# One step more of product buffers in an expert loop, and a reordered front, in a one-core attention and MoE kernel

### Which function is being tuned?

```python
y = layernorm(x)
Q, K = relu(y @ Wq.T + bq) * decay, relu(y @ Wk.T + bk) * decay
V = y @ Wv.T + bv                                  # per head
att = (Q @ (K.T @ V)) / (Q @ K.sum(0) + 1e-6) @ Wo.T + bo
x1 = x + layernorm(att)
z = layernorm(x1)
comb = normalized top-8 of softmax(z @ gate_w.T)   # 512 x 32, zeros elsewhere
glu = silu(z @ gate_proj[e]) * (z @ up_proj[e])    # for every expert e
out = x1 + layernorm(sum_e comb[:, e] * (glu @ down_proj[e]))
```

### What was edited?

Steps 2 and 3 write silu and the product into four tiles of `y_sb` (`early_glu`) instead of into `glu`. Their silu runs on ScalarE without waiting for the low halves of steps 0 and 1, and VectorE takes their product with up ahead of the weights too. On TensorE gate and up of step 4 come behind the first down product instead of behind the third, and down product 3 ahead of gate and up 5. In front, the second query product goes to bank 6 instead of bank 3 and no longer waits for the four biased key tiles, and the turn of batch 1 waits for `q_scaled`; the first turned half is copied in two pieces; the turn of tiles 3 and 2 moves ahead of the products with `wL`; the turn of the attention rows is cut into halves with key and value product 1 of batch 1 between them, and VectorE's order follows.

```diff
@@ -43,6 +43,7 @@
 FRONT, BACK = (0, 1), (2, 3)
 LAST_TILES = (0, 1, 2), (3,)
 SP_STORES, ACT_STORES = (0, 2), (1, 3)
+EARLY = (2, 3)
 ROW_CHUNKS = 3
 TURNED_CHUNKS = CHUNKS - ROW_CHUNKS
 LOWEST = -3e38
@@ -137,6 +138,7 @@
                             for n in (0, 2))
         KV = slice(D_MODEL, QKV)
         lastH, lastL = guH[:, 0, 0:D_MODEL], guL[:, 0, 0:D_MODEL]
+        early_glu = [y_sb[:, 0, n:n + 2].rearrange("p t c -> p (t c)") for n in (0, 2)]
         last_gluH, last_gluL = zH[:, 0, 0, :], zL[:, 0, 0, :]
         moe = att
 
@@ -152,7 +154,7 @@
             return a_bank(b, t if b == 0 else t % 2)
 
         def q_bank(b, m):
-            return a_bank(b, (0, 3)[m] if b == 0 else 2 + m)
+            return a_bank(b, (0, 6)[m] if b == 0 else 2 + m)
 
         def state_bank(b, m):
             return a_bank(b, 1 + m if b == 0 else m)
@@ -228,6 +230,7 @@
         q_scaled = sem("q_scaled")
         yT_psum = sem("yT_psum")
         yH_ready = sem("yH_ready")
+        yH_parts = sem("yH_parts")
         yL_ready = sem("yL_ready")
         q_psum = sem("q_psum")
         q_ready = sem("q_ready")
@@ -278,6 +281,10 @@
         moe_back = sem("moe_back")
         result_ready = sem("result_ready")
 
+        def glu_of(j, s):
+
+            return early_glu[j] if isinstance(s, int) and s in EARLY else glu[:, j, :]
+
         def rows(buf, b):
             return [buf[:, b, t, :] for t in range(TILES)]
 
@@ -396,14 +403,15 @@
             low_gu(3, 1, 3)
             low_dn(1, 1, 1)
             low_gu(4, 0, 4)
+            low_gu(5, 1, 5)
             low_dn(2, 0, 2)
-            low_gu(5, 1, 5)
+            low_gu(6, 0, 6)
             low_dn(3, 1, 3)
             low_dn(4, 0, 4)
-            for s in range(4, 8):
+            inverse_root(LN_ATT1)
+            low_dn(5, 1, 5)
+            for s in range(5, 8):
                 low_gu(s + 2, s % 2, s + 2)
-                if s == 4:
-                    inverse_root(LN_ATT1)
                 if s == 7:
                     inverse_root(LN_X11)
                 low_dn(s + 1, 1 - s % 2, s + 1)
@@ -457,10 +465,10 @@
                         if k == KD - 1 and t == [u for u in tiles if u // 2 == t // 2][-1] if wide else t == TILES - 1:
                             mm.then_inc(psum_sem, 1)
 
-            def turn_rows(b):
+            def turn_rows(b, tiles=range(TILES)):
 
                 read = (1, 1, 3, 3) if WIDE[b] else (1, 1, 2, 3)
-                turn(y_sb, b, 4 * b, [(o_ready, TILES * b + n + 1) for n in read], oT_psum, wide=WIDE[b])
+                turn(y_sb, b, 4 * b, [(o_ready, TILES * b + n + 1) for n in read], oT_psum, tiles, wide=WIDE[b])
 
             def queries(b, parts=range(KD)):
 
@@ -477,8 +485,8 @@
 
             def first_keys_values():
 
-                pe.wait_ge(yH_ready, 1)
                 for k in range(KD):
+                    pe.wait_ge(yH_parts, k + 1)
                     pe.wait_ge(wkvH_ready, k + 1)
                     for t in range(2):
                         product(kv_bank(0, t), zH[:, 0, k, t * P:(t + 1) * P], wH[:, k, KV], k == 0, False)
@@ -486,14 +494,13 @@
                 for t in range(2):
                     for k in range(KD):
                         product(kv_bank(0, t), zL[:, 0, k, t * P:(t + 1) * P], wH[:, k, KV], False, False)
+                turn_first((3, 2))
                 for k in range(KD):
                     pe.wait_ge(wkvL_ready, k + 1)
                     for t in range(2):
                         mm = product(kv_bank(0, t), zH[:, 0, k, t * P:(t + 1) * P], wL[:, k, KV], False, k == KD - 1)
                         if k == KD - 1:
                             mm.then_inc(kv_psum, 1)
-                    if k == 0:
-                        turn_first((3, 2))
 
             def turn_roots():
 
@@ -667,15 +674,16 @@
             keys_values(0, range(2, TILES))
             queries(0, range(1))
             turn_roots()
-            pe.wait_ge(kv_biased, TILES)
             queries(0, range(1, KD))
             states(0)
             pe.wait_ge(roots_ready, 1)
+            pe.wait_ge(q_scaled, KD)
             turn(y_sb, 1, BANK_TURNED_Y, halves(y_front, y_back, 1), yT_psum, wide=True)
             numerators(0)
             keys_values(1, range(1))
-            turn_rows(0)
+            turn_rows(0, FRONT)
             keys_values(1, range(1, 2))
+            turn_rows(0, BACK)
             projection(0, range(TILES))
             keys_values(1, range(2, 3))
             queries(1, range(1))
@@ -695,8 +703,10 @@
             gate_up(0, 0, 2, first_product)
             gate_up(0, 1, 3, first_product)
             down(0, 0, start=True)
+            gate_up(0, 0, 4, first_product)
             down(1, 1)
             down(0, 2)
+            down(1, 3)
 
             def turn_input():
                 pe.wait_ge(att_biased, 2 * TILES)
@@ -705,8 +715,8 @@
             beside = {
                 9: turn_input,
             }
-            for s in range(4, FIRST):
-                gate_up(0, s % 2, s)
+            for s in range(5, FIRST):
+                gate_up(0, s % 2, s, first_product if s == 5 else None)
                 if s == 12:
                     route(1)
                 down((s - 1) % 2, s - 1)
@@ -843,15 +853,15 @@
 
             def silu(j, s):
                 act.wait_ge(gate_psum, s + 1)
-                if not (isinstance(s, int) and s < 2):
-                    act.wait_ge(gluL_ready, s - 1)
-                nc.scalar.activation(glu[:, j, :], bank(BANK_G + j), ACT.Silu).then_inc(silu_ready, 1)
+                if not (isinstance(s, int) and s < 4):
+                    act.wait_ge(gluL_ready, s - 3 if isinstance(s, int) and s < 6 else s - 1)
+                nc.scalar.activation(glu_of(j, s), bank(BANK_G + j), ACT.Silu).then_inc(silu_ready, 1)
 
             def high_glu(j, s):
                 act.wait_ge(glu_ready, s + 1)
                 if not (isinstance(s, int) and s < 2):
                     act.wait_ge(down_psum, s - 1)
-                nc.scalar.copy(gluH[:, j, :], glu[:, j, :]).then_inc(gluH_ready, 1)
+                nc.scalar.copy(gluH[:, j, :], glu_of(j, s)).then_inc(gluH_ready, 1)
 
             def step(j, s, gu=None, dn=None, between=None, middle=None, after=None):
 
@@ -921,7 +931,8 @@
             act.wait_ge(x_mean, 1)
             nc.scalar.activation(y_sb[:, 0, 2, :], x_sb[:, 0, 2, :], ACT.Identity,
                                  bias=shift[:, LN_IN[0], 2:3]).then_inc(y_front, 1)
-            out_turned(zH, 0, BANK_TURNED_Y, yT_psum, yH_ready, wide=True, parts=range(1, 2))
+            act.wait_ge(yT_psum, 2)
+            nc.scalar.copy(half_of(zH, 0, True, 1), turned_half(BANK_TURNED_Y, True, 1)).then_inc(yH_ready, 2)
             act.wait_ge(wq_in, 16)
             nc.scalar.copy(wH[:, :, 0:D_MODEL], w_att[:, :, 0:D_MODEL]).then_inc(wqH_ready, 1)
             act.wait_ge(bq_in, 16)
@@ -961,18 +972,22 @@
             silu(1, 1)
             split_gu(3, 1, 3)
             split_dn(1, 1, 1)
+            silu(0, 2)
             act.wait_ge(ffn_in[1], 16)
             split_gu(4, 0, 4)
             high_glu(0, 0)
+            silu(1, 3)
             high_glu(1, 1)
-            silu(0, 2)
             split_gu(5, 1, 5)
-            silu(1, 3)
             split_dn(2, 0, 2)
             high_glu(0, 2)
+            silu(0, 4)
+            split_gu(6, 0, 6)
             split_dn(3, 1, 3)
             high_glu(1, 3)
             split_dn(4, 0, 4)
+            high_glu(0, 4)
+            split_dn(5, 1, 5)
             between = {
                 6: lambda: center(LN_ATT1, att[:, 1], rows(att, 1), att_back),
                 10: lambda: out_turned(zH, 1, 6, zT_psum, zH_ready),
@@ -1241,7 +1256,7 @@
 
             def low_glu(j, s):
                 dve.wait_ge(gluH_ready, s + 1)
-                nc.vector.tensor_tensor(gluL[:, j, :], glu[:, j, :], gluH[:, j, :], ALU.subtract).then_inc(gluL_ready, 1)
+                nc.vector.tensor_tensor(gluL[:, j, :], glu_of(j, s), gluH[:, j, :], ALU.subtract).then_inc(gluL_ready, 1)
 
             def step(b, g, j, s, between=None):
 
@@ -1260,12 +1275,12 @@
 
                 dve.wait_ge(silu_ready, s + 1)
                 dve.wait_ge(up_psum, s + 1)
-                nc.vector.tensor_tensor(glu[:, j, :], bank(BANK_U + j), glu[:, j, :], ALU.mult).then_inc(first_product, 1)
+                nc.vector.tensor_tensor(glu_of(j, s), bank(BANK_U + j), glu_of(j, s), ALU.mult).then_inc(first_product, 1)
 
             def times_weight(j, s):
                 dve.wait_ge(first_product, s + 1)
                 weights_here(0, s + 1)
-                nc.vector.tensor_tensor(glu[:, j, :], glu[:, j, :], weight_tiles[0][:, s, :], ALU.mult).then_inc(glu_ready, 1)
+                nc.vector.tensor_tensor(glu_of(j, s), glu_of(j, s), weight_tiles[0][:, s, :], ALU.mult).then_inc(glu_ready, 1)
 
             def steps(b, first, last):
 
@@ -1343,8 +1358,11 @@
                                     ALU.subtract).then_inc(y_front, 1)
```

(18 more changed lines are left out.)

### What did one profiled run look like?

One profiled execution on the slowest core, in us unless ns is written; L12 is line 12 of the kernel. 1 busy time (PEld: TensorE's weight loads), 2 busy tenths in 40 slices (PEclk: granted clock), 3 DMA queues, 4 the chain that ended last, 5 costly groups with the idle time before them and its releaser, 6 DMA issues.

```text
span 252.3 us, 3877 instructions
## 1 busy us (share of the span) xinstructions
PE 243.7 (97%) x1175; PEld 201.3 (80%) x1175; DVE 179.5 (71%) x356; ACT 137.5 (54%) x275; POOL 129.7 (51%) x120
## 2 busy tenths in 40 slices
PE   7999999997999999999999999999999999999992
PEld 2787988975888888888888888888888888888792
DVE  3889878788798668586666559976666565666676
ACT  5586761734665564485545445555555555545432
POOL 1812241434657555536566537656564747565522
PEclk9999999999999999999999999999999999999998
DMA  7999910174000000003620000110000000000002
GB/s 218 359 423 425 430 58 3 37 197 109 3 1 0 0 3 0 0 0 93 186 68 0 1 3 0 43 42 0 0 0 0 0 0 0 0 0 0 0 3 83
DMA packets 8405, 17.58 MB, mean 70 GB/s; under 512 B 2504, under 2 KB 5192, under 8 KB 7624
## 3 DMA queue, kind: packets, MB, share of 16 engines
q1 hardware_dynamic: 7816, 16.76, 19.1%
q10 hardware_dynamic: 576, 0.66, 0.8%
HBM read 16.23 MB, written 1.18 MB: 69 GB/s over the span
## 4 chain that ended last, share of the span: by engine, by line
PE 82%; DVE 9%; ACT 3%; DMA 3%; issue 2%; SPq 0%; POOL 0%; DVEq 0%
PE psum L441 48%; PE psum L430 30%; DMA turned<-comb_rows 1%; DMA comb_rows<-comb_turned 1%; PE psum L456 1%; PE psum L631 1%; DVE y_sb L1140 1%; DVE split L1244 1%; DVE zL L1082 1%; DVE glu L1268 1%; ACT turned L815 1%; ACT zH L752 1%; ACT y_sb L764 1%; DVE kv L1100 1%; PE psum L640 1%
## 5 line engine op out<-in xcount | busy, mean ns | idle before, releaser
L362 POOL TENSOR_TENSOR guL<-w_raw,guH 128x512 fp32r<-128x512 f32 x48 | 64.6, 1347 | 79.8 <-ACT guH L828 79.8
L441 PE MATMUL psum<-zH,guH 128*128 128x512 f32 x192 | 75.2, 392 | 0.0
L441 PE MATMUL psum<-zH,guL 128*128 128x512 f32 x192 | 74.8, 389 | 0.0
L430 PE MATMUL psum<-split 128*128 128x512 f32 x270 | 69.2, 391 | 1.3 <-ACT split L854 0.9
L1244 DVE TENSOR_TENSOR split<-glu,split 128x512 fp32r<-128x512 f32 x47 | 47.4, 1009 | 25.5 <-ACT split L854 25.3
L430 PEld LDWEIGHTS psum<-split 128*128 128x128 f32 x270 | 50.3, 188 | 12.7 <-POOL split L366 1.3
L441 PE MATMUL psum<-zL,guH 128*128 128x512 f32 x192 | 59.2, 389 | 0.0
L366 POOL TENSOR_TENSOR split<-w_raw,split 128x256 fp32r<-128x256 f32 x47 | 49.8, 1059 | 16.4 <-ACT split L833 16.4
L828 ACT CAST guH<-w_raw 128x512 fp32r<-128x512 f32 (+1 forms) x48 | 29.8, 621 | 29.3 <-PE psum L441 29.3
L854 ACT CAST split<-glu 128x512 fp32r<-128x512 f32 x47 | 29.2, 621 | 27.3 <-DVE glu L1254 24.3
L441 PEld LDWEIGHTS psum<-zH,guH 128*128 128x128 f32 x192 | 36.0, 188 | 7.8 <-issue 0.5
(11 more groups left out here) (136 smaller groups left out, 213.5 us busy)
## 6 DMA issues: line engine op xcount, KB each, us to landing
w_raw<-in_ffn_w SPq DMA_DIRECT2D x6, 1536.0 KB, 16.6
turned<-comb_rows SPq DMA_DIRECT2D x12, 128.0 KB, 3.1
kv<-comb_rows SPq DMA_DIRECT2D x12, 128.0 KB, 3.0
w_att<-in_w_qkvo SPq DMA_DIRECT2D x3, 256.0 KB, 5.1
x_sb<-in_x SPq DMA_DIRECT2D x3, 256.0 KB, 4.6
out<-att SPq DMA_DIRECT2D x6, 128.0 KB, 1.8
turned<-comb_rows SPq DMA_DIRECT2D x8, 64.0 KB, 2.2
kv<-comb_rows SPq DMA_DIRECT2D x8, 64.0 KB, 2.2
```

The source lines that it names most:

```text
L362: nc.gpsimd.tensor_tensor(guL[:, j, :], w_raw[:, c, 0:GU], guH[:, j, :], ALU.subtract).then_inc(guL_ready, 1)
L430: return nc.tensor.matmul(dst, lhs, rhs, start=start, stop=stop)
L441: mm = nc.tensor.matmul(dst, a, right[second], start=start and n == 0, stop=stop and n == last)
```

### How fast was the old version?

| what | before |
|---|---|
| median of 3 runs | 254.15 us |
| the profiled execution, device time | 254.09 us |
| its span in the profile | 252.3 us |
| TensorE (PE) busy | 243.7 us, 97% |
| PE busy from 0.00 to 16.00 us | 13.78 us |
| PE busy from 20.00 to 25.00 us | 4.61 us |
| PE busy from 25.00 to 58.00 us | 33.00 us |
| PE busy from 58.00 to 62.00 us | 2.72 us |
| PE in the chain of work that ended last | 82% |
| one 128x512 product of line 441 or 430 | 389 to 392 ns from start to end; they overlap |
| granted TensorE clock | 0.997 |

### What was expected?

The prediction took TensorE, running product behind product from about 61 us, to set the end by its earlier losses. 254.15 less 1.2 us (middle) and 0.6 us (front) gave 252.3 us, between 251.2 and 253.8.

### Did it help?

Change in run time: -0.61%.

The changed kernel takes 252.71 us (median of 8 runs, 252.17 to 253.48); the kernel before, timed beside it, 254.08 us (253.78 to 254.91). The ratio is 0.9939, with a 95% interval from 0.9928 to 0.9950: 1.4 us less by the medians, 1.5 by the ratio, and 1.3 to 1.8 by its interval.

A forecast was written before the change was run, and what follows sets the result against it.

The forecast's parts named there:

- the middle: Expert steps around gate and up 4: those products, worth about 2.7 us, fill the third down product's stop; 1.2 us saved.
- the front: TensorE's waits in front, 0.4, 0.4, 0.3 and 0.2 us, 1.3 us in all; 0.6 us counted as saved.
- such gains reach the end: TensorE from about 61 us on: time lost ahead sets the end almost one for one; front gains bring routing forward too.
- The third down product loses 1.9 us: Third down product: could start at 58.2, starts at 59.51; last two products, ready for 60.4, start at 61.04.
- Some comes back: First down product: step 0's low half delayed 0.2 to 0.4 us; down product 3 waits perhaps 0.4 us for GpSimd.
- Silu and product of step 2 are already there: Middle: when gate and up 4 fill the third down product's place, its step 2 inputs are ready; no separate size.
- the 0.3 us wait for the bank of the second query product returns as a wait for attention rows: Front: the 0.3 us bank wait probably returns at the attention rows, whose time ScalarE and VectorE set.
- the split copy makes the low half later: Front: copying the first turned half in two pieces delays its low half; no separate size given.
- The way to a slower kernel, 255.6 us: GpSimd and VectorE deliver halves of steps 0 and 3 over a microsecond late each, front gives nothing; slower: chance 0.05.

### Why was the prediction right, and where it was off?

The forecast was 252.3 us, 1.2 us less from the middle (the expert steps around gate and up 4) and 0.6 us less from the front; 252.71 us was measured, 1.4 us less than the kernel before beside it. The direction and the range (251.2 to 253.8 us) held. By the medians the gain is three quarters of what was forecast; its interval, 1.3 to 1.8 us, ends at the forecast.

**The main cause** is TensorE's order: gate and up 4, 2.7 us of products that wait for little, stand where the third down product used to stop. With those lines alone changed in the kernel before, it took 253.00 us against 254.10 us (ratio 0.9953, interval 0.9935 to 0.9971), and the stops between the first down product and gate and up 5 fell from 2.08 to 0.96 us. The front part alone gave 253.27 us (ratio 0.9968, interval 0.9956 to 0.9980). That such gains reach the end was forecast and held: from gate 0 to the first down product it is 14.8 us and from gate and up 5 to the end of the span 186.6 us, before and after.

**The third down product loses 1.9 us, not the 1.29 us of the idle times.** The reading held, by 0.1 us less. The prediction let twelve products start 0.23 us apart in 3.14 us and the third down product follow at 58.2. But twelve starts have eleven spacings, (3.14 - 0.39) / 11 = 0.25 us, and 58.2 is where the twelfth product starts; the thirteenth could start a spacing later, at 58.4. By the starts, all four down products and gate and up 4 lost 2.08 us before: 1.83 us at the third down product and 0.25 us in the first two (eleven spacings of 0.227 and a last product of 0.39 make 2.89 us, not 3.14). The idle times miss two things. They start at the listed end of a product, 0.16 us behind the time at which the next one would have started (0.39 less 0.23). And the product behind a wait is slower off: the last two of the third down product took 0.73 us together, where 0.39 + 0.23 = 0.62 would do. That makes 0.27 us for each of the two waits, 1.29 + 0.54 = 1.83 us.

**Some comes back: 0.2 to 0.4 us at the first down product, since VectorE takes the product of step 2 first, and perhaps 0.4 us at down product 3, which waits for low weights of GpSimd.** The mechanisms and the second size held. Gate and up 4 starts 1.78 us behind the first down product, a stop of 0.42 us, of which up to 0.25 us was there before; so the change added some 0.2 us, the low edge. Down product 3 stops for 0.43 us ahead and 0.13 us within. It waited for GpSimd, as forecast: weights ready for it at 62.2 us, a 1.50 us subtraction for step 6 in front. With the two subtractions exchanged, 0.25 us of these 0.56 were left. The middle part by itself won 1.07 us in the traces, against a forecast of 1.2, and 0.86 us in time (interval 0.5 to 1.2 us).

**"Silu and product of step 2 are already there", when gate and up 4 fill the place.** This is the step that misled, though not in the sum. It took the early buffers as what lets gate and up 4 hide the stop. They aren't needed. With the order and the front alone, and steps 2 and 3 in the shared buffers, the kernel took 252.32 us, ratio 0.9932 (interval 0.9906 to 0.9957), beside 0.9939 for the whole change. The shared buffer delays the product of step 2, and gate 4 and up 4 lose 0.25 us each behind its silu and its product, but its high half is only wanted 2.7 us later than before. The buffers alone, with TensorE's order kept, gave 253.90 us, ratio 0.9989. The same mistake stood in what I expected of the order alone, 0 to 0.5 us, where it gave 1.1 us.

**The front gives 0.6 us of 1.3 us of waits.** The term held: alone the front gave 0.83 us (interval 0.5 to 1.1 us), and gate 0 starts 0.6 us earlier on average in three traces with the new front than in four with the old (40.04 beside 40.68 us; the one with the late load left out). Two thoughts in it fared differently. That the 0.3 us wait for the bank of the second query product returns as a wait for attention rows was seen: with the front part alone the second query product came 0.87 us nearer to the first product, the first turn of attention rows only 0.39 us, with PE waiting 0.35 us for VectorE. That the split copy makes the low half later was too dark: VectorE's subtraction started 0.79 us behind the start of the copy, before 0.73, and the first product started some 0.2 us sooner behind it. The attention rows turned in halves gave more than their 0.4 us wait: the output projection started 19.37 us behind the first product before, 18.34 us with the front part alone, though the third row tile then stops for some 0.25 us behind a low half.

**The way to a slower kernel, 255.6 us,** wanted GpSimd and VectorE to slow each other until the halves of steps 0 and 3 come over a microsecond late each, and a front that gives nothing. The two did slow each other, as the last section shows, but the stops were about 0.2 us longer at the first down product and 0.56 us at down product 3.

What stays open: the parts in time (0.83 and 1.1 us for front and order) add up to 1.9 us, the whole change gave 1.4 and the change without buffers 1.7 us. Their intervals cover each other, so whether the buffers cost 0.2 us or nothing isn't settled. With the two subtractions of GpSimd exchanged the kernel with the buffers took 252.34 us and had 0.66 us of stops, the one without them 252.32 us and 0.81 us; so part of what the buffers save in stops was lost to GpSimd's order. What buffers bring to TensorE's new order with the other engines' orders unchanged wasn't run, nor were the five places in front one by one.

### What carries over to other kernels?

When an engine at its limit stops for operands, first look for later work in its own list that needs none of them, and put it there; that was three lines and gave the gain, while new buffers, with reordered silu, products and subtractions, gave none beside it that could be measured. Measure a stop by the starts of the operations against the spacing of the undisturbed loop, not by the idle column, which showed 0.26 us of the 0.43 us ahead of down product 3. And when one engine's stop goes, look at which helper now ends last: here it was a subtraction for three steps ahead in front of one that was wanted at once.

### What did the runs show of the hardware?

VectorE and GpSimd took turns on subtractions of tensors in SBUF, and did not slow each other evenly. In the changed kernel's timeline GpSimd's 128x512 subtraction runs from 57.50 to 59.20. VectorE's subtraction of two SBUF tensors, 0.68 us when undisturbed (the row at 56.17), starts by the trace at 57.97 and ends at 59.75, 0.55 us behind the end of GpSimd's. GpSimd's next, 0.73 us in the row at 62.61, is listed from 59.16 to 60.35, 0.60 us behind VectorE's end; VectorE's next, listed from 59.67, ends at 60.89, 0.54 us behind that. The Trainium skill, SBUF — State Buffer, section "Who interferes with whom", says that a VectorE instruction with two SBUF inputs contends with a GpSimd instruction that reads SBUF, and that the one that comes second is blocked until the first is done. The trace agrees. For costs in such a stretch this means: a VectorE subtraction behind a GpSimd one costs the rest of that one and its own time, here 1.78 us in place of 0.68.

A product of TensorE that starts behind a wait runs longer, and the next one starts later behind it. With TensorE's order alone changed, gate 4's first product was 0.50 us long, where 0.39 us is usual, and the second started 0.34 us behind it (57.47 and 57.81 us), where the loop has 0.227 us. So each of these stops costs some 0.1 us beside its wait.

The landing of the first weights varies from run to run: ScalarE's cast of the key and value weights waited until 6.40 us in the profiled run after, and started between 4.83 and 5.21 us in the seven others. It moved the first product to 7.17 us, where it started between 5.88 and 6.32 us in the others. By gate 0 it was 0.8 us (40.87 beside an average of 40.04 us with the same front), and that profiled execution took 0.56 us more than the median.
